# The squared weights' one-hots of an edge sort, made edge by edge instead of with the edges innermost

**Trace summary.** The page is one execution under the profiler, slowest core; times in us unless marked ns, Lnnn a source line. Parts: engine busy times, 40 slices in busy tenths (PEclk is TensorE's granted clock), DMA queues, the critical chain, the costliest instruction groups (busy, mean ns, idle before and its releaser), DMA issues.

```text
span 17670.2 us, 484246 instructions
## 1 busy us (share of the span) xinstructions
PE 11587.6 (66%) x137166; PEld 9227.4 (52%) x137167; DVE 12564.8 (71%) x42970; ACT 9079.8 (51%) x30201; POOL 9152.5 (52%) x9997
## 2 busy tenths in 40 slices
PE   4976777777774534555554666777776666777775
PEld 3666666666664532333333665555554665555554
DVE  6777777777771116888887677777777667777777
ACT  0077777777772324555553333555554333555554
POOL 0077777777777775555552002555554002555554
PEclk9977777777776665555555887555555887555555
DMA  1000000000008974555553665444443666444444
GB/s 58 0 3 2 2 2 2 2 2 2 2 3 307 349 256 157 188 186 184 185 187 101 223 229 197 143 143 144 143 144 109 207 229 202 144 144 143 144 142 128
DMA packets 1087008, 2269.86 MB, mean 128 GB/s; under 512 B 281027, under 2 KB 683843, under 8 KB 961092
## 3 DMA queue, kind: packets, MB, share of 16 engines
q1 hardware_dynamic: 811716, 1842.86, 30.8%
q0 software_dynamic: 273536, 407.45, 9.3%
HBM read 1445.60 MB, written 804.09 MB: 127 GB/s over the span
## 4 chain that ended last, share of the span: by engine, by line
issue 23%; POOL 19%; PE 8%; DMA 5%; DVE 4%; SPq 1%; DVEq 1%; POOLq 0%; ACT 0%; ACTq 0%
POOL arena L714 12%; POOL arena L704 7%; PE bank L1771 5%; DMA arena<-tail_one_hots 5%; PE bank L1847 1%; DVE arena L1264 1%; PE bank L1813 1%; PE bank L1803 1%; DVE arena L1447 1%; PE bank L1887 0%; DVEq L1450 0%; DVE arena L1259 0%; SPq L565 0%; ACT arena L807 0%; DVE arena L1388 0%
## 5 line engine op out<-in xcount | busy, mean ns | idle before, releaser
L714 POOL DMA_INDIRECT arena<-tail_rows,idx_c x2904 | 2875.1, 990 | 3357.2 <-DVE idx_c L1291 2708.6
L678 POOL DMA_INDIRECT sorted_records<-arena x3232 | 3454.3, 1069 | 1861.3 <-DVE arena L1149 994.6
L1847 PE MATMUL bank<-arena 128*128 128x65 bf16 x34560 | 2384.1, 242 | 2079.4 <-POOL arena L704 1953.0
L1847 PEld LDWEIGHTS bank<-arena 128*128 128x128 bf16 x34560 | 1973.8, 129 | 3040.9 <-issue 1650.3
L704 POOL TENSOR_TENSOR arena<-arena 128x260 bf16<-128x260 f32 x2880 | 1811.5, 629 | 2855.4 <-DVE arena L1447 2815.1
L851 ACT ACTIVATE arena<-arena,expo 128x65 f32<-128x65 f32 x11520 | 3036.6, 334 | 11.7
L1771 PE MATMUL bank<-arena 128*128 x34560 | 2130.1, 233 | 1230.0 <-DMA arena<-tail_one_hots 504.0
L768 ACT ACTIVATE arena<-arena 128x98 bf16<-128x98 bf16 x9696 | 2775.5, 374 | 0.0
L1388 DVE CUSTOM_DVE_ANT_0 arena<-bank,arena 128x512 bf16<-128x512 f32 x2880 | 1983.6, 689 | 1109.7 <-PE bank L1813 766.6
L1771 PEld LDWEIGHTS bank<-arena 128*128 128x128 bf16 x34560 | 2026.0, 114 | 1334.5 <-issue 1302.9
L807 ACT COPY arena<-bank 128x256 f32<-128x256 f32 x2880 | 1077.8, 374 | 2280.8 <-PE bank L1771 2266.2
(11 more groups left out here) (271 smaller groups left out, 18520.0 us busy)
## 6 DMA issues: line engine op xcount, KB each, us to landing
tail_rows<-arena SPq DMA_DIRECT2D x360, 1056.0 KB
arena<-tail_one_hots SPq DMA_DIRECT2D x240, 1024.0 KB, 7.2
arena<-head_one_hots SPq DMA_DIRECT2D x240, 1024.0 KB, 6.5
arena<-edge_one_hots SPq DMA_DIRECT2D x960, 256.0 KB, 3.0
arena<-tail_lo_rows SPq DMA_DIRECT2D x120, 1024.0 KB
tail_one_hots<-arena SPq DMA_DIRECT2D x120, 1024.0 KB
arena<-head_lo_rows SPq DMA_DIRECT2D x120, 1024.0 KB
head_one_hots<-arena SPq DMA_DIRECT2D x120, 1024.0 KB, 9.4
```

The lines of the kernel that those rows point to most:

```text
L678: g.indirect_dma_start(out=rec_d, out_offset=bass.IndirectOffsetOnAxis(ap=dest8[k][:, s:s + 1], axis=0), in_=rec8[k][:, 4 * s:4 * s + 4], ...
L714: g.indirect_dma_start(out=gin[u * CH + n], out_offset=None, in_=rows_d, in_offset=bass.IndirectOffsetOnAxis(ap=idx_c[u % 2][:, n:n + 1], ...
L1847: ins = t.matmul(banks[5 + n % 2][:, 0:W0], edge_oh[n // 2][:, (n % 2 * R + r) * P:(n % 2 * R + r + 1) * P], cut, start=r == 0 and k == 0, ...
```

**Old kernel.**

- median of 3 runs: 17693.07 us (17686.61 to 17699.57)
- the profiled execution: time: 17672.13 us
- its span: 17670.2 us
- busy over the span: PE, DVE, ACT, POOL: 66%, 71%, 51%, 52%
- busy from 2500 to 3500 us, within the ranking: PE, DVE, ACT, POOL: 737.63, 784.03, 734.93, 776.85 us
- mean granted TensorE clock in that stretch: 0.75
- weight load of `add_squares` in that stretch (L1694, PEld): 728 times, 160 ns each
- contiguous weight loads of the same size there (L1713, L1686): 114 and 99 ns each

**Computes.**

```python
row, col = (edge_index[0], edge_index[1])
sq = jax.ops.segment_sum(edge_attr * edge_attr, row, num_segments=N)
ea = edge_attr / jnp.maximum(jnp.sqrt(sq), EPS_NORM)[row]
...
ex = jnp.exp(alpha - amax[row_f])
denom = jax.ops.segment_sum(ex, row_f, num_segments=N)
...
out = jax.ops.segment_sum(a[:, None] * xn[col_f], row_f, num_segments=N)
```

**Modification.**

`squares` calls `one_hot` in place of `by_value`, which compares the same numbers but writes them edge by edge, and reads the key of an edge with a step of zero over the innermost dimension; `add_squares` takes the weights of an edge as 128 neighbouring elements instead of every eighth.

```diff
@@ squares, VectorE
                 at_least(dve, sq_mm, grp - 1)
-                by_value(oh_hl[b], hl_bf, grp * GROUP, P)
+                one_hot(oh_hl[b], hl_bf, grp * GROUP, P)
                 v.tensor_copy(w8[b].rearrange("p (n s) -> p n s", n=3),
@@ add_squares, TensorE
                 pe.wait_ge(sq_ready, grp + 1)
-                hl = oh_hl[b].rearrange("p (c s) -> p s c", s=GROUP)
                 for s in range(GROUP):
-                    ins = t.matmul(squares, hl[:, s, :], oh_w[b][:, 3 * s * NT:3 * (s + 1) * NT],
+                    ins = t.matmul(squares, oh_hl[b][:, s * P:(s + 1) * P], oh_w[b][:, 3 * s * NT:3 * (s + 1) * NT],
                                    start=False, stop=False, skip_group_check=True)
                 ins.then_inc(sq_mm, 1)
```

**Outcome.** The kernel needs nearly the same time, 0.43% more.

The kernel after takes 17767.06 us (median of 6 runs, 17753.96 to 17776.07) against 17693.85 us for the kernel before on the same chip: 73 us slower, a ratio of 1.0043 with a 95% interval of 1.003 to 1.0056 (53 to 99 us). The two profiled executions lie further apart, 103 us: spans of 17670.2 and 17773.3 us.

What follows compares the result with a forecast made beforehand. GpSimd's scatters were taken to bound the ranking stage; longer holds of 0.30 and 0.15 us per group, 0.45 us times 404, gave 182 us. Forecast 17,865 us, range 17,740 to 17,970.

Steps and rivals of the forecast that it cites:

- Its own sum: Ranking stage: 0.30 us plus 0.15 us more hold per group, together 0.45 us, times 404 groups: 182 us.
- That GpSimd sets the pace, and that the gaps stay at 0.3 us: Ranking stage: GpSimd issues 3232 scatters of 1069 ns each, idle only 0.3 us between two in the stretch shown.
- That a scatter that begins 0.12 us into the squares' one-hot would lose 0.53 us more: Squares' one-hot directly following the others, about 51 of 91 groups: hold grows 0.53 us, 0.30 per group on the mean.
- That in the groups where VectorE had waited for TensorE the loss would grow by 0.34 us: Other 40 of 91 groups, phase by chance: hold about 1.1 us instead of 0.57, 0.34 more, 0.15 per group.
- That the groups keep their kind: Squares' one-hot: the sum applies the kernel before's split, about 51 of 91 groups at once, 40 after waiting for TensorE.
- 0.5 us more VectorE work per group was called free: Ranking stage: VectorE waits for scatters to land, so 0.53 us more work per group is free in itself.
- That TensorE's faster weight loads are worth nothing: Ranking stage: whatever TensorE saves by reading its weights at stride one was called free, with no term in the sum.
- The other side that was named: Squares' one-hot: shifted phase removes present holds, up to 0.44 us in 51 of 91 groups; about 17,595 us; faster 0.08.
- the rival that VectorE's work as such is the cost: Put in the experiments, without a chance: VectorE's own loop sets the pace, 0.53 us more work per group costs.

Runs made afterwards that it cites:

- when the sums of squares were zero: The kernel after without the squares' one-hots, buffers zeroed once ahead of the rounds: 17638.06 us, ratio 0.9988 (0.9979 to 0.9998).

**Why the prediction was half right.**

The measured outcome, 73 us slower (53 to 99), has one main cause: while VectorE runs a one-hot, GpSimd can't begin a scatter (an indirect DMA of one column of records); the squares' one-hot grew from 0.69 to 1.22 us, and the time for which it held scatters from 109 to 219 us over the stage. VectorE makes three one-hots for a group, two for the ranking and then that of the squares; the ranking's first held 14 us less (181 to 167). The sum is 97 us, and the ranking stage grew by 99 us in the profiled executions, which lie 103 us apart. GpSimd is the engine that sets this stage's pace, with gaps of 0.3 us between scatters, so held time is lost time. With VectorE's part of the change alone the kernel was 93 us slower, with TensorE's part alone as fast as before (ratio 1.0002).

The forecast was 17,865 us (17,740 to 17,970), 172 us over the kernel before. Its own sum gave 182 us and not 172. Direction and mechanism were right, the measured 17767.06 us lies in the range, and the size was more than twice what was measured.

- That GpSimd sets the pace, and that the gaps stay at 0.3 us: right, but for two gaps of over 1 us. In the profiles of all eight kernels the stage is 4146 to 4160 us plus the held time.
- That a scatter that begins 0.12 us into the squares' one-hot would lose 0.53 us more: right, 0.43 us before and 0.96 after.
- That in the groups where VectorE had waited for TensorE the loss would grow by 0.34 us: the difference was right, from 0.055 to 0.374, that is 0.32. The levels were not: scatters at chance phases would give 0.13 and 0.47 us by the same working, so part of this is luck.
- That the groups keep their kind, with the squares' one-hot straight behind the ranking's two in 51 of 91 and after a wait for TensorE in the others: this is the step that failed. In the whole stage 230 of 402 were straight behind before, and 118 after; 112 groups moved from a mean loss of 0.96 to one of 0.37 us, worth 112 x 0.586 = 66 us. With the shares of before the sum of the forecast comes out again (402 x (0.57 x 0.53 + 0.43 x 0.32) = 177 us); less the 66, and less the 14 us at the ranking's first one-hot, it is 97.
- Why they moved: 0.5 us more VectorE work per group was called free, since VectorE waited for scatters to land. It is free on GpSimd's side, but it uses up that slack, and the next wait takes its place. The waits show that: TensorE waits longer for VectorE's reads of the ranks (95 to 125 us in a stretch of 1000), and VectorE more often for TensorE's sums two groups back. The kernel before with only three VectorE comparisons added, which held scatters for only 4 us, shows the same: straight behind in 100 of 402 groups. TensorE's contiguous weights are not the main reason: alone they left about 209, against 230 before.
- That TensorE's faster weight loads are worth nothing: right. They fell from 160 to 138 ns, and TensorE's part alone moved the time by a ratio of 1.0002 (0.9992 to 1.0011).
- The other side that was named, a shift of phase that frees the holds and makes the kernel faster: the phase did shift, and took the 66 us off, but that was not enough to turn the sign. Of the 284 squares' one-hots after a wait 82 held nothing, and the others still held (before, 132 of 172 held nothing).

What speaks against the rival that VectorE's work as such is the cost: 0.59 us more of it per group in three short comparisons cost 35 us, 0.61 us in a second one-hot 95 us, and the 60 us between them are the 58 us between their held times. A one-hot has two tensors in SBUF as inputs, and held every scatter that began well inside it (632 of 632 in the kernel before).
Open: writing the one-hot as two instructions brought nothing (17747.52 us, 89 us over before), since a scatter was let in between the halves 206 times and kept out 100 times, and the ranking's one-hot took back the rest; what decides who gets in was not tried. Nor was it tried why the layers after the sort took 78 us longer when the sums of squares were zero.

**What to carry to other kernels.**

Where GpSimd issues DMAs back to back, price a long VectorE instruction with all its inputs in SBUF by how long it keeps the next issue from beginning, and not by VectorE's slack alone. That loss depends on the phase between the two engines, so count it by kind of group, and ask which kind each group becomes when VectorE's slack shrinks. A layout that costs VectorE its faster form to save TensorE weight loads is worth nothing where TensorE waits anyway.

**What the runs showed of the hardware.**

- A scatter that began over 0.06 us ahead of a one-hot is not disturbed by it; one that begins over 0.05 us inside it is held until 0.13 us before its recorded end. The slower form (1.22 us for 1024 elements, key read at step zero) holds for its whole length just as the faster form does (0.69 us).
- Around the beginning of a one-hot, from 0.06 us ahead to 0.05 us behind, it goes either way. In the kernel before 6 of 43 such scatters were held and in the kernel after 5 of 46; where the scatter ran through, the one-hot took up to 0.07 us longer instead. With the three comparisons 99 of 100 were held, 97 of them about 0.05 us ahead. What decides it was not tried.
- A comparison of 128x128 f32 numbers with one scalar per partition (0.28 us) holds in the same way, 50 of 50 scatters; the reads of PSUM with one SBUF tensor (`scalar_tensor_tensor`, up to 0.48 us) held none of 750.
- Splitting such an instruction does not dependably let GpSimd in between: of 306 scatters caught in the first half, 100 were held through both.
- The profile can name the wrong releaser: "POOL <- DVE arena L1149" stands at a scatter in nearly every group, 0.04 us after that instruction's end, but is no wait for it. Only the first scatter of a group of 8 waits for destinations in the program. In the kernel before, 384 of 404 times a scatter begins within 0.07 us of that end, and there it is the third to the eighth of its group of 8 (228 times the fourth), never the first. By the timelines it is a matter of phase: the ranking's first one-hot holds a scatter, and the next one then begins there.
- Weight loads at a stride of 8 bf16 elements took 160 ns, and contiguous ones in the same place 138 ns (131 with TensorE's part of the change alone), at a mean granted clock of 0.75 to 0.76.
